# FFN of an adaLN transformer block: a ring of eight PSUM banks, absolute values on ScalarE, result stores on GpSimd's queue, alternating weight groups

**Profiler page.** The page is one execution under the profiler, slowest core; times in us unless marked ns, Lnnn a source line. Parts: engine busy times, 40 slices in busy tenths (PEclk is TensorE's granted clock), DMA queues, the critical chain, the costliest instruction groups (busy, mean ns, idle before and its releaser), DMA issues.

```text
span 2286.8 us, 31369 instructions; the slowest of 8 cores (2266.7 to 2286.8 us)
## 1 busy us (share of the span) xinstructions
PE 1773.6 (78%) x10247; PEld 626.3 (27%) x10416; DVE 1601.6 (70%) x1745; ACT 1378.9 (60%) x1472; POOL 59.7 (3%) x79
## 2 busy tenths in 40 slices
PE   0577868888888888888888874786677787777777
PEld 0233312222222222222222221232233333332333
DVE  3566558676676767666767766848588888888892
ACT  4444469999999999999999994965421111111200
POOL 1000000000000000000000010000000000000000
PEclk9799989999999999999999997998799998988989
DMA  9743264232322223113122272111223233233224
GB/s 274 135 115 75 52 179 158 71 84 61 87 57 59 84 61 91 53 60 84 61 80 66 61 183 91 38 42 37 68 98 111 92 129 110 102 119 111 92 92 138
DMA packets 124267, 215.10 MB, mean 94 GB/s; under 512 B 68304, under 2 KB 68432, under 8 KB 120528
## 3 DMA queue, kind: packets, MB, share of 16 engines
q1 hardware_dynamic: 93696, 149.12, 21.2%
q0 software_dynamic: 30128, 59.77, 10.7%
q10 hardware_dynamic: 288, 4.19, 0.6%
HBM read 186.98 MB, written 34.47 MB: 97 GB/s over the span
## 4 chain that ended last, share of the span: by engine, by line
PE 33%; ACT 18%; DVE 18%; issue 12%; DVEq 11%; DMA 7%; SPq 1%; ACTq 1%; POOL 0%; POOLq 0%
ACT pb L585 15%; PE pv_ps L1177 7%; PE s_ps L1159 7%; PE aux L1107 4%; PE sm_ps L1185 4%; DVEq L1016 3%; DVEq L980 3%; DVE qt L1018 2%; PE gu_ps L1266 2%; DVE hq L1034 2%; PE dn_ps L1288 2%; DMA xs<-x 2%; DVEq L724 2%; DVEq L1001 2%; DMA wv<-wqkv 1%
## 5 line engine op out<-in xcount | busy, mean ns | idle before, releaser
L585 ACT ACTIVATE pb<-s_ps,negc 128x1024 bf16<-128x1024 f32 x1024 | 1063.0, 1113 | 129.1 <-PE s_ps L1161 126.7
L1159 PE MATMUL s_ps<-qb,kb 64*128 64x512 bf16 x1024 | 379.5, 383 | 150.7 <-ACT pb L585 133.7
L1161 PE MATMUL s_ps<-qb,kb 64*128 64x512 bf16 x1024 | 387.1, 391 | 0.0
L1177 PE MATMUL pv_ps<-pb,vb 128*64 128x512 bf16 x2048 | 321.9, 394 | 28.5 <-DVE so L850 27.8
L624 ACT ACTIVATE qa<-qt 128x2048 bf16<-128x2048 f32 (+1 forms) x32 | 57.7, 1803 | 309.0 <-DVE qt L1003 309.0
L1266 PE MATMUL pj_ps<-h2q,wgu 128*128 128x512 bf16 x689 | 178.8, 415 | 75.3 <-DVE hq L1034 73.8
L1107 PE MATMUL aux<-h,wqk 128*128 128x512 bf16 x660 | 202.6, 392 | 20.8 <-DVE nall L749 10.5
L1266 PE MATMUL gu_ps<-h2q,wgu 128*128 128x512 bf16 x690 | 174.4, 407 | 45.0 <-DVE hq L1034 43.9
L1288 PE MATMUL dn_ps<-hq,wd 128*128 128x512 bf16 x691 | 172.2, 410 | 44.3 <-DMA wd<-wq_dr 43.3
L1185 PE MATMUL sm_ps<-pb,ones 128*32 128x512 bf16 x2048 | 205.9, 392 | 0.0
L1159 PEld LDWEIGHTS s_ps<-qb,kb 64*128 64x128 bf16 x1024 | 92.2, 93 | 404.1 <-issue 397.8
(11 more groups left out here) (131 smaller groups left out, 2100.1 us busy)
## 6 DMA issues: line engine op xcount, KB each, us to landing
wgu<-wq_dr SPq DMA_DIRECT2D x44, 1024.0 KB, 4.9
wd<-wq_dr SPq DMA_DIRECT2D x41, 512.0 KB, 4.8
xs<-x SPq DMA_DIRECT2D x8, 2048.0 KB, 13.9
wtile<-wmod POOLq DMA_DIRECT2D x16, 1024.0 KB, 5.1
wq_dr<-wout SPq DMA_DIRECT2D x32, 512.0 KB, 3.7
wtile<-wgate POOLq DMA_DIRECT2D x11, 1024.0 KB, 8.1
wtile<-wup POOLq DMA_DIRECT2D x11, 1024.0 KB, 8.3
wtile<-wdown POOLq DMA_DIRECT2D x10, 1024.0 KB, 8.6
```

Of the source, the lines that this page charges most:

```text
L585: e.activation(pbuf[G % NPB][:], s_ps[G % 2][:], AF.Exp, bias=negc[pp % 2][:], scale=0.125).then_inc(s_E, 1)
L1159: e.matmul(s_ps[G % 2][:, 0:512], kb[u][0:64, P * kt:P * (kt + 1)], qb[u][0:64, QS * qs:QS * (qs + 1)], start=True, stop=True, tile_positi ...
L1161: e.matmul(s_ps[G % 2][:, 512:1024], kb[u][64:128, P * kt:P * (kt + 1)], qb[u][64:128, QS * qs:QS * (qs + 1)], start=True, stop=True, tile ...
L1177: e.matmul(pv_ps[64 * hi:64 * hi + 64, :], vb[pp % 2][:, kt + u, 64 * hi:64 * hi + 64], pbuf[(G + u) % NPB][:, QS * hi:QS * (hi + 1)], sta ...
```

**Starting point.**

| what | value |
|---|---|
| time, median of three | 2278.46 us (2278.37 to 2284.7) |
| profiled execution, its own time | 2288.37 us |
| span of the slowest core in it | 2286.8 us |
| spans of the 8 cores | 2266.7 to 2286.8 us |
| granted TensorE clock, mean, slowest core | 0.94 of full speed |
| PE busy (matmul) | 1773.6 us, 78% |
| VectorE busy | 1601.6 us, 70% |
| ScalarE busy | 1378.9 us, 60% |
| GpSimd busy | 59.7 us, 3% |

**Computes.**

```python
def fp4_quant_dequant(x):               # blocks of 16 along the last axis
    xb = x.reshape(x.shape[:-1] + (x.shape[-1] // 16, 16))
    scale = jnp.maximum(jnp.max(jnp.abs(xb), axis=-1, keepdims=True) / 6.0, 1e-12)
    idx = jnp.searchsorted(_MID, jnp.abs(xb / scale))
    return (_GRID[idx] * jnp.sign(xb / scale) * scale).reshape(x.shape)

def fp4_linear(x, w):
    return jnp.einsum('bsk,nk->bsn', fp4_quant_dequant(x), fp4_quant_dequant(w))

def ffn(x):                             # 1024 -> 2816 -> 1024
    h = silu(fp4_linear(x, w_gate)) * fp4_linear(x, w_up)
    return fp4_linear(h, w_down)

h = layernorm(x) * (1 + ca) + sa
x = x + ga * attention(h)               # 16 heads of 64, 4096 tokens
h = layernorm(x) * (1 + cb) + sb
return x + gb * ffn(h)                  # 4 sequences of 4096 tokens
```

**Change tried.**

- The eight PSUM banks of the FFN are one ring (`banks`): an up step takes the next two, a down tile the next one, and the matmul waits for the reader of the bank's last tenant. Before, up steps took turns on two pairs and down tiles on four other banks.
- The absolute values at the head of a piece's quantisation are taken by ScalarE (`absolute`) instead of VectorE; `qa` has three buffers for it. `scales` then has four side steps.
- What ScalarE does for the pieces of step n (`after`) now stands behind the silu of step n + 1 in its program.
- The result stores are issued from GpSimd's queue instead of SyncE's.
- The four groups of hidden rows are multiplied in an order that depends on the output tile (`DN_ORDER`), and SyncE's reloads follow it.
- Buffers are moved in SBUF to make room; a few that were apart share memory.

```diff
-        qa = [sb(f"qa{i}", [P, QN], BF16, m6) for i in range(2)]
+        qa = [sb(f"qa{i}", [P, QN], BF16, m6) for i in range(3)]
...
-        rc = sb("rc", [P, 512], F32, m6)
-        silu_sb = sq
+        xsq = silu_sb = sq
         with contextlib.ExitStack() as m6s:
             mean_ps = [psum(f"mean_ps{i}", P, QS, m6s) for i in range(2)]
             ex2_ps = [psum(f"ex2_ps{i}", P, QS, m6s) for i in range(2)]
         dn_ps = [psum(f"dn_ps{i}", P, QS, m6) for i in range(4)]
         pj_ps = [psum(f"pj_ps{i}", P, QS, m6) for i in range(2)]
         gu_x = [psum(f"gu_ps{i}", P, QS, m6) for i in range(2)]
-    h2q_i, hq_i, qa_i = h2q[:].bitcast(I32), [v[:].bitcast(I32) for v in hq], [v[:].bitcast(I32) for v in qa]
-    g_ps, u_ps = [gu_x[0], pj_ps[0]], [gu_x[1], pj_ps[1]]
+    ring = gu_x + pj_ps + dn_ps
...
+    DN_ORDER = ((3, 0, 1, 2), (0, 1, 2, 3), (2, 3, 0, 1), (2, 0, 1, 3))
...
-        pieces, order, count, ends = [], [], {}, {}
+        pieces, order, count, ends, beside, ready = [], [], {}, {}, {}, []
         queue, run, pending = [], [], []
-        size = {"n": 2, "f": 5, "b": 3}
+        size = {"n": 2, "f": 4, "b": 3}
         def push_x(k):
             pieces.append(("x", k, KC, 256, 0, 0))
             queue.append(("f", len(pieces) - 1))
+            ready.append(len(pieces) - 1)
         def push_h(q, g):
             for c0, n, m in HP[HP0[g]:HP0[g + 1]]:
                 pieces.append(("h", q, n, min(512, QN // n), c0, m))
                 queue.append(("f", len(pieces) - 1))
+                ready.append(len(pieces) - 1)
+        def begin(slot):
+            while ready and (ready[0] < 3 or ("b", ready[0] - 3) in ends):
+                i = ready[0]
+                if pieces[i][0] == "x" and not all(("n", k) in ends for k in ((pieces[i][1],) if pieces[i][1] < 2 else range(4, 8))):
+                    break
+                beside.setdefault(slot, []).append(("abs", ready.pop(0)))
         def step(slot):
+            begin(slot)
             if not run:
                 if queue and not (pending and len(pending) > 1):
...
             if not run:
                 ends[item] = slot
+                if item[0] != "b":
+                    beside.setdefault(slot, []).append(({"n": "mod", "f": "mag"}[item[0]], item[1]))
+                begin(slot)
             return True
...
+    def banks():
+        at, tenant, gu, dn = 0, [None] * 8, [], []
+        for kind, q in STAGES:
+            for i in range((FIC if kind == "up" else KC) * q, (FIC if kind == "up" else KC) * (q + 1)):
+                width = 2 if kind == "up" else 1
+                old = [tenant[(at + k) % 8] for k in range(width)]
+                (gu if kind == "up" else dn).append(
+                    (at % 8, max([n + 1 for k, n in filter(None, old) if k == "up"], default=0),
+                     max([n + 1 for k, n in filter(None, old) if k == "down"], default=0)))
+                for k in range(width):
+                    tenant[(at + k) % 8] = (kind, i)
+                at += width
+        return gu, dn
+    GU_AT, DN_AT = banks()
...
                     nxt = m + 1
-                    for g, (c0, n) in enumerate(HG[:3]):
-                        per = n // 2
-                        if nxt < 4 * KC and nxt % (KC // per) == 0:
-                            e.wait_ge(s_dc, 3 * m + g + 1)
+                    for g in DN_ORDER[m % 4]:
+                        per = HG[g][1] // 2
+                        if g < 3 and nxt < 4 * KC and nxt % (KC // per) == 0:
+                            if g == DN_ORDER[m % 4][-1]:
+                                e.wait_ge(s_dn, m + 1)
+                            else:
+                                e.wait_ge(s_dc[g], sum(DN_ORDER[i % 4][-1] != g for i in range(m + 1)))
                             e.dma_start(wd[g][:], wq_dr[WD0[g] + (nxt // (KC // per)) % per]).then_inc(d_wd[g], 16)
-                    e.wait_ge(s_res, m + 1)
-                    e.dma_start(out_r[:, oc, QS * q:QS * (q + 1)],
-                                x_own[:, oc, QS * q:QS * (q + 1)]).then_inc(d_out, 16)
         e.wait_ge(d_out, 16 * 4 * KC)
         barrier(e, 3)
...
                 load_piece(nxt)
                 nxt += 1
         barrier(e, 2)
+        for m in range(4 * KC):
+            q, oc = divmod(m, KC)
+            e.wait_ge(s_res, m + 1)
+            e.dma_start(out_r[:, oc, QS * q:QS * (q + 1)],
+                        x_own[:, oc, QS * q:QS * (q + 1)]).then_inc(d_out, 16)
         barrier(e, 3)
...
             size = PIECES[i][2] * PIECES[i][3]
             e.wait_ge(s_qt, i + 1)
-            e.activation(qa[i % 2][:, 0:size], qt[i % 2][:, 0:size], AF.Abs, scale=4194304.0).then_inc(s_qa, 1)
+            e.activation(qa[i % 3][:, 0:size], qt[i % 2][:, 0:size], AF.Abs, scale=4194304.0).then_inc(s_qa, 1)
+        def absolute(i):
+            kind, k, n, w, c0, m = PIECES[i]
+            if kind == "x":
+                e.wait_ge(s_h2, k + 1)
+            else:
+                e.wait_ge(s_mu, FIC * k + c0 + n)
+            if i >= 3:
+                e.wait_ge(s_h2q if PIECES[i - 3][0] == "x" else s_hq, NTH[i - 3] + 1)
+            e.activation(qa[i % 3][:, 0:n * w].rearrange("p (c n) -> p c n", c=n), place(i), AF.Abs).then_inc(s_ab, 1)
         def after(slot):
-            for k in MOD_AT.get(slot, ()):
-                modulate(k)
-            for i in MAG_AT.get(slot, ()):
-                magnitude(i)
+            for kind, i in BESIDE.get(slot, ()):
+                {"mod": modulate, "mag": magnitude, "abs": absolute}[kind](i)
         for jj in range(KC * NQS):
             qs, oc = divmod(jj, KC)
...
                     e.wait_ge(s_gu, n + 1)
                     if n >= 2:
                         e.wait_ge(s_mu, n - 1)
-                    e.activation(silu_sb[n % 2][:], g_ps[n % 2][:], AF.Silu).then_inc(s_si, 1)
-                    after(("g", n))
+                    e.activation(silu_sb[n % 2][:], ring[GU_AT[n][0]][:], AF.Silu).then_inc(s_si, 1)
+                    if n > FIC * q:
+                        after(("g", n - 1))
+                after(("g", FIC * (q + 1) - 1))
             else:
                 for m in range(KC * q, KC * (q + 1)):
                     after(("d", m))
...
+        def scales(i):
             kind, k, n, w, c0, m = PIECES[i]
-            if kind == "x":
-                return h2q[:, :, w * k:w * (k + 1)], h2q_i[:, :, w // 2 * k:w // 2 * (k + 1)]
-            return (hq[k % 2][:, c0:c0 + n, w * m:w * (m + 1)],
-                    hq_i[k % 2][:, c0:c0 + n, w // 2 * m:w // 2 * (m + 1)])
-        def scales(i):
-            kind, k, n, w, c0, m = PIECES[i]
-            src, src_i = place(i)
+            src = place(i)
             b = i % 2
             if kind == "x":
                 e.wait_ge(s_h2, k + 3 if k < 2 else 8)
-            a3 = qa[b][:, 0:n * w].rearrange("p (c n) -> p c n", c=n)
-            mx, sh = qs_[b][:, 0:w], rc[:, 0:w]
-            e.tensor_scalar(qa_i[b][:, 0:n * w // 2].rearrange("p (c n) -> p c n", c=n), src_i,
-                            0x7fff7fff, None, ALU.bitwise_and)
-            e.drain()
-            yield
+            a3 = qa[i % 3][:, 0:n * w].rearrange("p (c n) -> p c n", c=n)
+            mx, sh = qs_[b][:, 0:w], qa[i % 3][:].bitcast(F32)[:, 0:w]
+            e.wait_ge(s_ab, i + 1)
+            if n == 2:
+                e.drain()
             half = n // 2
...
-            e.tensor_tensor(hq[q % 2][:, c, :], silu_sb[n % 2][:], u_ps[n % 2][:],
+            e.tensor_tensor(hq[q % 2][:, c, :], silu_sb[n % 2][:], ring[GU_AT[n][0] + 1][:],
...
-            e.scalar_tensor_tensor(xs, dn_ps[m % 4][:], gbcol[:, oc:oc + 1], xs,
+            e.scalar_tensor_tensor(xs, ring[DN_AT[m][0]][:], gbcol[:, oc:oc + 1], xs,
...
+                    at, mu, res = GU_AT[n]
                     if n == 1:
                         e.wait_ge(s_pjev, KC * NQS)
-                    if n >= 2:
-                        e.wait_ge(s_mu, n - 1)
-                    for half, ps in enumerate((g_ps, u_ps)):
+                    if n == 2:
+                        e.wait_ge(s_spr, NQS)
+                    if mu:
+                        e.wait_ge(s_mu, mu)
+                    if res:
+                        e.wait_ge(s_res, res)
+                    for half in range(2):
                         w3 = wgu[k % 2][:, half, :].rearrange("p (c n) -> p c n", c=KC)
                         for kc in range(KC):
-                            i = e.matmul(ps[n % 2][:], w3[:, kc, P * (c % 2):P * (c % 2 + 1)],
+                            i = e.matmul(ring[at + half][:], w3[:, kc, P * (c % 2):P * (c % 2 + 1)],
                                          h2q[:, kc, QS * q:QS * (q + 1)], start=(kc == 0), stop=(kc == KC - 1))
                     i.then_inc(s_gu, 1)
             else:
                 for oc in range(KC):
                     m = KC * q + oc
-                    if m >= 4:
-                        e.wait_ge(s_res, m - 3)
```

(56 more changed lines are left out.)

**Effect.** Faster: a run takes 2.6% less time than it did.

The changed kernel takes 2220.8 us (2219.26 to 2223.79, four runs) against 2278.41 us (the kernel before, median of four now): ratio 0.9742, 95% interval 0.9722 to 0.9762. In a second set of runs it took 2220.99 us, ratio 0.9721 (0.9699 to 0.9743).

What follows compares the result with a forecast made beforehand. The prediction took VectorE, its work and its waits for ScalarE, to set the pace where the change acts; 50 + 20 + 6 - 3 = 73 us less gave 2205 us, 8 times in 10 between 2180 and 2240 us.

Steps and rivals of the forecast that it cites:

- The absolute values: At the head of pieces' quantisation: they leave VectorE, 13.7 us for larger hidden pieces, an estimated 20 us with all others.
- new waits: At each piece's start VectorE may wait out a trip over ScalarE, and the magnitude comes one silu later: 3 us off.
- Stores and groups: Down stages: of TensorE's 43.3 us weight waits perhaps 15 us saved, only the last stage counting in full: 6 us.
- The ring "brings little": FFN banks: by itself it brings little, since VectorE and not TensorE is the limit; no separate size given.
- the silu's term: FFN up steps: silu ahead of the magnitude, with TensorE up to three steps in front, saves 50 of 62.9 us waits.
- The way to the other side: Each of 32 pieces has VectorE wait for both ScalarE visits: 160 us in against 76, near 2360 us; slower 0.04.

**Why the prediction was right or wrong.**

The forecast was a gain of 73 us, to 2205 us, inside a range of 2180 to 2240 us; measured were 2220.8 us, a gain of 57.6 us in the medians and of 67.0 us (678.0 to 611.0 us) in the FFN as the traces show it. (FFN: from VectorE's first multiply to its last residual, median of the cores; its stages are up 0, up 1, down 0, up 2, down 1, up 3, down 2 and down 3. The profiled execution of the kernel before took 2288.37 us, 10 us above its median, which is about the difference between the two gains.) The direction and the main cause were right; the terms of the sum were not.

**The main cause is the silu's place in ScalarE's program.** ScalarE took the magnitude of a piece, which waits for VectorE's scaled values, ahead of the silu that VectorE's next multiply needs, so each waited for the other in turn. Early in up 0 the modulation of the FFN's input stood ahead of the silu in the same way. With this order changed alone, in the kernel before and with nothing else of the change, the time fell from 2282.3 to 2210.0 us (ratio 0.9688, 0.9669 to 0.9707) and the FFN from 678.0 to 605.8 us. VectorE's wait for the silu fell from 75.3 to 2.9 us, the same amount. With this order alone undone in the changed kernel the time was 2295.34 us, a little over the kernel before. The forecast gave it 50 us, out of 62.9 us of such waits ahead of one of the two groups of multiplies, and counted on the ring for it. The mechanism was right and the size too small: the other group's 12.4 us go as well, nearly the whole wait goes, and the ring is not needed, because with two bank pairs already the gate product comes in time for VectorE. The forecast put all of the wait down to the magnitude; 51.2 of the 75.3 us stood behind it and 19.1 us behind the modulation.

**The absolute values: a forecast gain of 20 us, less 3 us for new waits; nothing came of it.** VectorE did lose 20.9 us of work, but with the absolute values put back on VectorE the FFN was 608.4 us against 611.0 us. The step that failed is that work taken from VectorE counts in full. Two things took it back. VectorE waits 18.7 us for ScalarE's absolute values, 12.2 us of it within the FFN, where 3 us had been allowed. And the plan counts side steps, not time: with the cheapest step gone, the early stages draw more work forward (15 pieces have their scaled values by the end of down 0, against 13; up 0, up 1 and down 0 are longer by 29 us together) and early in up 3 VectorE has no piece to work on and follows TensorE, one multiply each 3.45 us. Down 2 gives 23.4 us of it back (65.0 to 41.6 us).

**Stores and groups: a forecast of 6 us, for the last stage alone; undoing both cost 25.4 us of FFN (636.4 against 611.0 us), about 3 us of it in the last stage.** The step that failed is that only the last stage counts, because VectorE is the limit in the others. That held in the kernel before, where VectorE was busy for 54.5 of the 59.6 us of down 2 on the slowest core. In the changed kernel VectorE is busy there for only 34.7 of 41.6 us, so TensorE and its weights set the pace. With the stores on SyncE's queue a reload stood behind a store that waited for VectorE, and TensorE's waits for these weights were 78.8 us instead of 13.0 us. So the parts do not add up, as the length of down 2 shows: 58.4 us with the silu's place alone (and without the ring), 57.1 us with the absolute values moved but stores and groups as before, 65.0 us with stores and groups changed but the absolute values on VectorE, and 41.6 us with both. Which of the two, the stores or the groups, is worth how much was not measured; the store's place is shown as the cause of the longest of these waits only (17.26 us).

**The ring "brings little": it held.** With two pairs and four other banks again, the FFN was 618.2 us, 7.2 us longer, all in up 3. TensorE's waits for the multiply did rise from 65.9 to 118.1 us, but mostly off the path.

That the sum came as near as it did is in part luck: the silu's term was 22 us too small, and the absolute values, entered at 17 us after the waits, brought none.

Together, the silu's place alone brings 72.2 us of FFN and the other four parts, on top of it, cost 5.2 us (611.0 against 605.8 us). In the times, the ratios 0.9688 (alone) and 0.9742 and 0.9721 (the whole change, two runs) point the same way, but these were not taken in one comparison and the second interval overlaps, so only the trace shows this difference. Half of the 5.2 us comes with the move of the absolute values: with that alone undone the FFN is 608.4 us. One probable source of the other half is the order of the groups: a down stage now begins with the group that is quantised last. With the absolute values on VectorE, TensorE waited 32.1 us ahead of down 3 for that last piece, and down 2 took 65.0 us against 58.4 us with the silu's place alone, where the first group can begin earlier and TensorE had no wait of this kind. This is argued from the program and that wait; no run undid the order by itself. Behind the FFN the stores on GpSimd's queue cost a little more: from the start of the last residual to the end of the span it is 5.4 us, against 3.3 us in the kernel before and with stores and groups undone.

The way to the other side (each piece costing VectorE two waits of 2.5 us for ScalarE, time near 2360 us) did not come: VectorE waited for the first of the two visits, the absolute values, in four places, 18.7 us in all, and its step behind the second, the magnitude, in none. What came nearest to it was the changed kernel with the silu back behind the pieces' work, where the waits for the silu rose to 99.9 us.

**What to carry to other kernels.**

Where an engine serves two consumers in program order, put first what is ready and waited for (here the next step's silu), and what still waits for its input behind it; this one move of an instruction was worth all of the gain. Taking work from the busiest engine pays only if the schedule lets that engine use the time: a plan that counts steps must be counted anew when a step gets cheaper. A store that waits for a slow engine should not stand ahead of the loads that feed a fast one.

**What the runs showed of the hardware.**

- The same absolute values cost ScalarE 1.91 us for 128x2048 bf16 and VectorE 0.68 us, as a bit mask over 128x1024 int32: the move made the operation itself 2.8 times longer. In the whole kernel ScalarE's busy time rose by 54.6 us, with 57.2 us of these absolute values in it (38.0, 15.0 and 4.2 us by form), while VectorE's fell by 22.2 us.
- Stage times can be fixed by the order of the programs to an unexpected degree: in its two profiled executions the changed kernel's stages up to down 2 agree within 0.1 us in their medians, and a change that acts in one stage leaves others untouched (two bank pairs for the ring: the same 112.6, 109.1 and 60.3 us in the first three). So a stage table tells a gain of a few us that times with intervals of 0.2% cannot.
